# A two-layer decoder: TensorE takes the differential attention's units in pairs, and the last layer's steps get another PSUM slot

**Profile.** The page is one execution under the profiler, slowest core; times in us unless marked ns, Lnnn a source line. Parts: engine busy times, 40 slices in busy tenths (PEclk is TensorE's granted clock), DMA queues, the critical chain, the costliest instruction groups (busy, mean ns, idle before and its releaser), DMA issues.

```text
span 1440.9 us, 20725 instructions
## 1 busy us (share of the span) xinstructions
PE 1298.2 (90%) x7490; PEld 888.1 (62%) x7490; DVE 866.9 (60%) x1780; ACT 743.5 (52%) x1910; POOL 261.7 (18%) x286
## 2 busy tenths in 40 slices
PE   6988998898999999899999987997999999989863
PEld 4666665555665668677777766885566556546441
DVE  3687777665757653466455474413765766866654
ACT  3778687675757653111111112222877676776741
POOL 3333233001000001302000011201221222223122
PEclk8999899999999999999999999999999999999995
DMA  6012001200000000111113003020000000000000
GB/s 235 1 67 95 23 1 44 95 1 1 1 1 1 1 1 1 41 39 59 39 39 141 1 1 131 0 110 37 1 1 1 1 1 1 8 1 1 8 1 15
DMA packets 11906, 44.94 MB, mean 31 GB/s; under 512 B 4496, under 2 KB 7312, under 8 KB 9376
## 3 DMA queue, kind: packets, MB, share of 16 engines
q1 hardware_dynamic: 10368, 41.39, 7.7%
q0 software_dynamic: 1008, 2.17, 0.5%
q10 hardware_dynamic: 432, 0.07, 0.0%
HBM read 42.58 MB, written 1.05 MB: 30 GB/s over the span
## 4 chain that ended last, share of the span: by engine, by line
PE 70%; DVE 12%; ACT 9%; issue 6%; POOL 2%; DMA 1%; POOLq 0%; ACTq 0%; DVEq 0%
PE banks L1577 33%; PE banks L1756 8%; PE banks L1744 7%; PE banks L1735 6%; PE banks L1865 4%; ACT work L931 3%; PE banks L1629 2%; DVE x_nm L1208 2%; ACT work L1073 2%; DVE work L1404 1%; PE banks L1868 1%; ACT work L891 1%; DVE a_nm L1172 1%; DVE work L1192 1%; PE banks L1638 1%
## 5 line engine op out<-in xcount | busy, mean ns | idle before, releaser
L939 ACT ACTIVATE work<-banks 128x512 f32<-128x512 f32 x256 | 141.4, 596 | 133.0 <-PE banks L1744 130.9
L931 ACT ACTIVATE work<-banks,x_nm 128x512 f32<-128x512 f32 x256 | 173.7, 690 | 34.2 <-DVE x_nm L1208 33.8
L1744 PEld LDWEIGHTS banks<-ident,work 128*128 128x128 f32 x1024 | 112.1, 143 | 123.3 <-issue 81.5
L1208 DVE TENSOR_REDUCE x_nm<-banks 128x2 f32<-128x1024 f32 x128 | 156.1, 1220 | 44.4 <-PE banks L1735 43.2
L1744 PE MATMUL banks<-ident,work 128*128 128x128 f32 x1024 | 148.7, 287 | 20.9 <-ACT work L921 9.0
L1577 PE MATMUL banks<-XT,fold 128*128 128x256 f32 x608 | 155.3, 392 | 9.5 <-DVE work L1404 7.4
L1735 PE MATMUL banks<-side,work 64*128 64x512 f32 x512 | 146.4, 647 | 1.1 <-ACT work L931 1.1
L1577 PEld LDWEIGHTS banks<-XT,fold 128*128 128x128 f32 x608 | 109.6, 193 | 36.7 <-issue 12.1
L1756 PE MATMUL banks<-work,kvr 128*64 128x256 f32 x1024 | 126.9, 391 | 0.5 <-DVE work L1225 0.5
L891 ACT ACTIVATE work<-banks,a_nm 128x256 f32<-128x256 f32 x256 | 118.3, 485 | 16.7 <-DVE a_nm L1172 14.2
L1577 PE MATMUL banks<-XT,work 128*128 128x256 f32 x384 | 98.1, 402 | 26.8 <-ACT side L870 11.9
(11 more groups left out here) (221 smaller groups left out, 2157.0 us busy)
## 6 DMA issues: line engine op xcount, KB each, us to landing
staged<-in_chunks SPq DMA_DIRECT2D x8, 2304.0 KB, 9.2
staged<-in_m_experts SPq DMA_DIRECT2D x8, 1344.0 KB, 5.9
work<-in_d_w SPq DMA_DIRECT2D x2, 1024.0 KB, 11.6
X<-in_x SPq DMA_DIRECT2D x4, 256.0 KB, 4.6
work<-in_d_win SPq DMA_DIRECT2D x1, 1024.0 KB, 8.1
out_x<-X SPq DMA_DIRECT2D x4, 256.0 KB, 2.1
work<-in_a_wq SPq DMA_DIRECT2D x1, 512.0 KB, 4.2
work<-in_a_wk SPq DMA_DIRECT2D x1, 512.0 KB, 6.7
```

Of the source, the lines that this page charges most:

```text
L931: ins = act.activation(x_P[:, i % 3, a, :], view(scores, 2, LC)[:, a, :], ACT.Exp, bias=x_nm[:, i % 4, a:a + 1], accum_out=x_rs[:, i % 4, ...
L939: free(act.activation(turned(i, a), view(e, LT, P), ACT.Copy), e)
L1208: dve.tensor_reduce(x_nm[:, i % 4, :], view(e, 2, LC), AX.X, ALU.max, negate=True)\
L1744: ins = pe.transpose(view(e, LT, P)[:, k], x_P[:, i % 3, a, k * P:(k + 1) * P], ident[:, :])
```

**Starting point.**

| what | value |
|---|---|
| time, median of 3 runs (range) | 1439.48 us (1437.68 to 1445.92) |
| profiled execution: its own time / its span | 1442.85 us / 1440.9 us |
| busy over the span | PE 90%, DVE 60%, ACT 52%, POOL 18% |
| 120 to 160 us, 40 us of the differential attention: busy PE / DVE / ACT, granted clock | 34.82 / 33.54 / 32.02 us, 0.99 |
| 1100 to 1200 us, second latent attention with the last FFN: busy PE / DVE / ACT | 92.70 / 66.92 / 71.80 us |
| `a_k` copy to SBUF (DVE, L1156), in 100 to 260 us | 4.2 us for 10 |
| one half of the mix (DVE, L1192), mean of one; a unit has two | 477 ns |
| PE waits in 1080 to 1395 us: L1744 (transposes) for DVE L1515 (dequantising) | 4.2 us, 4 times |
| PE wait for POOL L842 (`d_gate`) in 800 to 960 us | 5.2 us |

**Reference program.**

```python
q1, k1, q2, k2, v = (_heads(x @ w.T) for w in (q1_w, k1_w, q2_w, k2_w, v_w))
attn1 = softmax(einsum('bhqd,bhkd->bhqk', q1, k1) / scale)
attn2 = softmax(einsum('bhqd,bhkd->bhqk', q2, k2) / scale)
out = einsum('bhqk,bhkd->bhqd', attn1 - lam * attn2, v)     # then @ o_w.T
...
g = _qlinear(qx, sx, sc, w_gate, up_reorder_index, out_idx=down_reorder_index)
u = _qlinear(qx, sx, sc, w_up, up_reorder_index, out_idx=down_reorder_index)
t = silu(g) * u
qt, st, sct = _reorder_quantize_x(t, down_reorder_index)
y = _qlinear(qt, st, sct, w_down, down_reorder_index)
```

**Change tried.** In an even iteration i TensorE now makes the scores of i and i+1, then one input product (`a_q` or `a_k`, two units apart rather than one), then the transposes of i-3 and i-2. The maxima become a step `a_max` of their own and stay one per iteration. The last layer's products inside the latent attention move from the transposes' two slots to the one slot of `x_heads`, each in an iteration of its own. In the inner layer `d_gate(0)` moves ahead of the steps of its iteration, and `d_silu(2)` behind `d_x(3)`.

```diff
     for i in range(n + 6):
         b, at = divmod(i, H)
+        if i < n and i % 2 == 0:
+            add("a_scores", i)
+            add("a_scores", i + 1)
         if i < n:
-            add("a_scores", i)
-        if 3 <= i < n + 3:
-            add("a_turn", i - 3)
+            add("a_max", i)
+        if i < n and i % 2 == 0 and i // 4 + 1 < n // 4:
+            add(("a_q", "a_k")[i % 4 // 2], i // 4 + 1)
+        if i % 2 == 0:
+            for k in (i - 3, i - 2):
+                if 0 <= k < n:
+                    add("a_turn", k)
         if i < n:
             add("a_exp", i)
         if 2 <= i <= n + 1:
@@
-        if i < n and i % 4 < 2 and i // 4 + 1 < n // 4:
-            add(("a_q", "a_k")[i % 4], i // 4 + 1)
@@
-            steps += [(5 + 4 * t + k, e) for k, e in (
-                (0, ("f_g", m, 0)), (0, ("f_g", m, 1)), (1, ("f_u", m, 0)), (1, ("f_u", m, 1)), (1, ("f_silu", m)),
-                (2, ("f_product", m)), (3, ("f_scale", m)), (4, ("f_rescale", m)), (5, ("f_exponent", m)),
-                (6, ("f_sum", m)), (7, ("f_round", m)), (8, ("f_t", m)), (9, ("f_y", m)), (10, ("f_add", m)))]
+            pace = (0, 0, 1, 1, 1, 2, 3, 4, 5, 6, 7, 8, 9, 10) if b == NB - 1 else ((0, 1, 2, 3, 2, 4, 5, 6, 7, 8, 9, 10, 11, 12), (0, 1, 2, 3, 2, 4, 5, 6, 7, 7, 8, 9, 10, 11))[t]
+            steps += [(5 + 4 * t + k, e) for k, e in zip(pace, (
+                ("f_g", m, 0), ("f_g", m, 1), ("f_u", m, 0), ("f_u", m, 1), ("f_silu", m), ("f_product", m),
+                ("f_scale", m), ("f_rescale", m), ("f_exponent", m), ("f_sum", m), ("f_round", m), ("f_t", m),
+                ("f_y", m), ("f_add", m)))]
@@
-             34: [("d_conv", 1, 0), ("d_z", 1), ("norm", "D", 2), ("d_conv", 1, 1), ("scale", "D", 2),
-                  ("norm", "G", 2), ("d_conv", 1, 2), ("scale", "G", 2), ("d_gate", 0)],
+             34: [("d_gate", 0), ("d_conv", 1, 0), ("d_z", 1), ("norm", "D", 2), ("d_conv", 1, 1), ("scale", "D", 2),
+                  ("norm", "G", 2), ("d_conv", 1, 2), ("scale", "G", 2)],
@@
-    (HEADS, ("a_heads", "x_heads")),
+    (HEADS, ("a_heads", "x_heads", "f_sel", "f_g", "f_u", "f_t", "f_y")),
@@
-            def a_scores(e):
+            def a_max(e):
                 i = e[1]
-                full(dve, e)
-                dve.tensor_reduce(a_nm[:, i % 4, :], view(e, 4, S), AX.X, ALU.max, negate=True)\
+                scores = ("a_scores", i)
+                full(dve, scores)
+                dve.tensor_reduce(a_nm[:, i % 4, :], view(scores, 4, S), AX.X, ALU.max, negate=True)\
                     .then_inc(a_max_ready, 1)
```

More of the change, by code:

```diff
@@ L303, in schedule @@
     rest = [("xt", "H", 0), ("d_m1", 0, 0), ("d_m1", 0, 1),
-            ("d_out", 1), ("norm", "H", 1), ("d_conv", 2, 2), ("scale", "H", 1), ("d_conv", 2, 3), ("d_silu", 2),
-            ("xt", "G", 3), ("d_x", 3), ("d_m2", 0), ("norm", "E", 0), ("d_conv", 3, 0), ("scale", "E", 0),
+            ("d_out", 1), ("norm", "H", 1), ("d_conv", 2, 2), ("scale", "H", 1), ("d_conv", 2, 3),
+            ("xt", "G", 3), ("d_x", 3), ("d_silu", 2), ("d_m2", 0), ("norm", "E", 0), ("d_conv", 3, 0), ("scale", "E", 0),
             ("d_z", 3), ("d_conv", 3, 1), ("d_gate", 2), ("d_conv", 3, 2),
@@ L1564, in _ @@
                     "m_a2": m_a2, "m_y": m_y, "m_sy": residual,
-                    "norm": norm, "scale": scale, "a_k": a_k, "a_heads": a_heads, "a_scores": a_scores, "a_inverse": a_inverse, "a_mix": a_mix,
+                    "norm": norm, "scale": scale, "a_k": a_k, "a_heads": a_heads, "a_max": a_max, "a_inverse": a_inverse, "a_mix": a_mix,
                     "a_out": residual,
```

**Effect.** New time over old: 1.0534, so slower.

| | before | after |
|---|---|---|
| time, median of 4 runs each (range) | 1441.43 us (1437.68 to 1445.92) | 1518.67 us (1515.82 to 1521.18) |
| ratio, 95% interval | 1 | 1.0534 [1.0492, 1.0575] |
| profiled execution: its own time / its span | 1442.85 / 1440.9 us | 1520.96 / 1518.9 us |
| first to last maximum of the differential attention | 224.2 us | 309.2 us |
| the rest of the span behind the last maximum | 1196.2 us | 1188.7 us |

The kernel became slower by 77 us. The two profiled spans differ by 78.0 us: the first stage takes 85.0 us more, what follows 7.5 us less, and half a microsecond falls ahead of it. All of the net loss is made in the 64 units of the differential attention.

A forecast was written before the change was run, and what follows sets the result against it. The prediction took a loop tying TensorE and ScalarE together to bound the differential attention, 270 us against 224. With 8 us given back elsewhere, 1439.5 + 46 - 8 = 1477 us, 8 times in 10 between 1455 and 1500.

The forecast's parts named there:

- The loop: Differential attention: from the end of one pair's exponentials ScalarE waits for TensorE's scores, product and transpose; 7.7 us a pair.
- The size of the loop: Differential attention: pairs of 7.7 us (a_q copy adds 0.3) and 8.6 us, four units 16.6 us, stage 270 us against 224.
- the durations taken from the kernel before: Differential attention loop: scores 1.1, product 1.0, first transpose 0.7, two copies 1.2, two units of exponentials 3.6 us.
- the folds in the gap: Differential attention: value products and folds fit into TensorE's 3 us gap under the exponentials.
- The removed wait: Differential attention: TensorE's wait of a_k for the slot that a_q's copy frees disappears, 8.3 us.
- The give-back elsewhere: Outside the differential attention: d_gate earlier about 3 us, last layer's own slot about 5 us, together -8 us.
- The other side: Differential attention: TensorE's queue alone sets the pace, only removed waits count (8 and some 12), 1420 us; faster, chance 0.08.

**Why the forecast was right in direction and too small.**

**Main cause.** The new order makes TensorE and ScalarE take turns in the differential attention, and TensorE's idle time in that loop lowers its own clock. Between the first and the last of the 64 row maxima the kernel took 309.2 us instead of 224.2. ScalarE waited 124.5 us there for TensorE's transposes and products (28.5 before), TensorE's scores 55.8 us for ScalarE's exponentials (1.0 before), and TensorE's granted clock fell from 0.93 to 0.77. With the old order of the attention put back and the rest of the change kept, the stage took 224.3 us and the kernel 1424.8.

**The loop (right).** The forecast said that the second scores of a pair wait for the exponentials of unit i-1, with product and transposes behind them and ScalarE's copies ahead of the next exponentials. The trace has just that order: from the last exponential of a pair to the first of the next 6.7 us pass. Before, ScalarE had to wait only for one scores and one transpose, 1.13 and 0.66 us (and, in two units of four, one product), and the exponentials of the other unit, 1.81 us, covered the first two. With only the transposes single again the stage still took 290.9 us, with only the scores single 282.9, with only the product moved to the end of its iteration 290.7. In each of the three ScalarE still waited 56 to 73 us for the transposes (80.2 in the changed kernel, each nearly over the whole stage).

**The size of the loop (sound at the clock it assumed, for the plain pairs).** The forecast took 16.6 us for four units and 270 us for the stage, from durations of a stretch at full clock. With added products that hold the clock at 1.00, four units with little weight folding took 16.1 us; before they took 12.1. The whole stage took 284.7 us with them, at 0.96, and about 263 us without the share of the chain that the added products have. That last figure is an estimate; no run shows it.

**The step that failed: the durations taken from the kernel before.** "16 x 16.6 = 266, with some copies on ScalarE 270 us" used 1.1 us for scores and 1.0 for the product, their lengths at full clock. In the changed kernel the product took 2.08 us in the stretches at 1.2 GHz, and the mean clock was 0.77. The forecast did not ask what the new waits would do to TensorE's clock. The stage took 309 - 270 = 39 us more than the forecast's sum, and at least 24.5 us are the clock: the added products raised it to 0.96 and made the kernel 24 us faster, with 65.7 us of added products on TensorE. In the four units above, the same loop takes 18.8 us at 0.73 and 16.1 at 1.00. By the Trainium skill, "TensorE: Matmul & The Clock Gate", section "What's actually happening", the gate's default is the throttled state and activity releases it; the trace agrees: 0.77 with 66 us of TensorE idle in 309, and 0.96 with 32 us idle in 285.

**A smaller step that failed: the folds in the gap.** The forecast put the value products and the weight folds at nothing, as they were to fit under the exponentials. In the changed kernel four units with two larger folds took 19.3 us at a clock of 0.91, and four with little folding 18.8 at 0.73. What this adds to the stage was not measured by itself.

**The removed wait (right).** The forecast let TensorE's 8.3 us of waiting for the slot that a_q's copy frees disappear, and they are gone. They counted for nothing in a loop bound elsewhere.

**The give-back elsewhere (right in sign; the size was luck).** Forecast 8 us, 3 for `d_gate` and 5 for the last layer's own slot; the span behind the stage shrank by 7.5. The inner layer alone gave back 14.9 us (92.2 to 77.3 us between the same products). `d_gate` ahead of its iteration took away a wait of 5.2 us, and `d_silu(2)` behind `d_x(3)`, which the forecast put at nothing, one of 7.2 us; the products behind each wait had run at a lower clock as well (0.58 and 0.67, against 1.00 in the changed kernel's stretch). The last layer gave back 4.4 us (271.4 to 267.0 from its first to its last quantisation). Against these 19.3 us stand 11.8 us lost in places that the forecast did not name: 5.1 between the last maximum of the differential attention and the first of the latent one, 2.5 from there to the inner layer's stretch, 2.2 between the inner layer and the last, 2.0 at the end. With the attention's old order the gain was 16 us by the ratio (0.9889 of 1441) and 19.9 by the spans, and the first two losses were not there (0.2 and 3.5 us less than before instead). These are figures of one profiled execution each, and executions of the kernel before differ by up to 8.2 us; only the 14.9 us came out the same in two kernels.

**A later theory that fell.** That ScalarE's copies ahead of the exponentials close the loop by themselves: with the transposes' copies put behind, the stage took 318.9 us, 9.7 more. TensorE's weight folding, which shares the transposes' slots, then waited 15.1 us for the copies, with the scores behind it, and ScalarE still waited 40.0 us for the product whose copy (`a_q`) stayed ahead of the exponentials.

**The other side.** The forecast's way to a faster kernel, 1420 us, needed TensorE's queue alone to set the pace in the attention; TensorE's 55.8 us of waiting for the exponentials refute it. Its other half put the removed waits elsewhere at some 12 us; with the attention's old order 16 us were measured.

**What to carry to other kernels.**

When steps are grouped on an engine that takes its list in order, add up what stands between the release of a buffer and the result that the releasing engine waits for. If that is more than the work that the other engine has left to do meanwhile (here 1.8 us of exponentials), the two engines alternate, however busy each was before. And when a change gives TensorE new idle time, do not price its products by the kernel before: give the range a case with the stage at the lower clock. A sum that comes out right should be checked term by term: here 19.3 us given back and 11.8 us lost look like the 8 us forecast.

**What the runs showed of the hardware that was not expected.**

- Adding work made the kernel faster: 65.7 us of products that nobody reads took 24 us off (1518.67 to 1494.41 us), by the clock alone.
- Two waits of TensorE in the kernel before slowed what came behind them. After 7.23 us idle, the 16 instructions of the next product took 5.20 us; in the changed kernel, after 0.73 us idle, the same 16 took 3.69. The granted clock was 0.67 from 893.0 to 897.7 us before, and 1.00 in the changed kernel's whole stretch from 911.2 to 988.5 us.
- The clock can stay at the lower level while TensorE counts as busy nearly all the time. From the windows view of the kernel with the later copies: 

```profile
142.00:150.00 8.00, 7.88 (x31) 5.72 (x30) 4.28 (x8) 2.38 (x8) 1.04 (x1) 0.50 0.00 1
```

  7.88 of 8 us busy, and 0.50 granted. The instructions of that stretch are 32-row scores, one input product and transposes; a slow instruction fills its time, so a high busy share is no proof of a high clock.
